# A gated cross-attention and local-attention stack on one core: the SyncE queue in order of production, and the MLP's middle part and output in another PSUM bank

## The chip, the cores and the metric

The kernel runs on one core of a Trainium2 chip. The metric is the device time of one execution in microseconds (us). All arithmetic that matters here is fp32. TensorE (PE) does the matmuls, ScalarE (ACT) and VectorE (DVE) read the PSUM banks, GpSimd (POOL) works on SBUF alone, and SyncE (SP) issues DMAs, one after the other and each behind the waits that stand ahead of it in its queue.

## The reference

The input `x` is 16 sequences of 128 tokens and 128 features. A gated cross-attention comes first (layer norm, 8 heads over a context of 128 tokens, output projection, `x += tanh(g) * ...`). Then a layer norm and a stack of six layers, whose result is added with a second gate. Each layer is

```
x = attn_layer(shift_tokens(x), Wqkv[i], ...) + x    # 16 heads of 64, windows of 32 that see themselves and the one before
x = ffn_layer(shift_tokens(x), ...) + x              # layer norm, (a * gelu(gate)) @ W2, 341 wide
```

`shift_tokens` moves the second half of the features by one token. In `attn_layer`, q and k are normalised per head and rotated; the softmax runs over 64 keys per query. Almost the whole time goes into the six layers.

## The kernel before

A tile is one sequence in one layer (128 tokens); there are 96 tiles `t`, 16 per layer, in 48 pairs `q`, 8 per layer (`NP`). Every engine runs its own written-out list of steps, `body(q)`, in which the steps of several pairs interleave: PE's body of pair q holds products of tiles 2q to 2q+2, scores of tiles 2q and 2q+1, and the output projections and the MLP of pairs that are up to two behind. The bodies of q = 3 to 45 are a loop, the others are unrolled. Steps are called by a name and an offset d: `attend(q, -1)` is the value product of tile 2q-1. One run of the body is called a turn here.

The order on PE near the change, in the middle of the body, is: `mlp_in(q-2, 2)` (third 85-wide chunk of the MLP's middle part, L1566), scores of the even tile, `mlp_in(q-2, 0)`, `mlp_in(q-2, 1)`, `turn_q`, the products `q1` and `k1` of the odd tile (L1457), `mlp_out(q-2)` (L1579), `attend(q, -1)` (first a one-column matmul, L1516, then 96 matmuls, L1524), `project(q, -2, 0)` (first quarter of the output product of an even tile, L1540), `turn_q`, the second quarter, a value product, the third quarter, the transposes of the probabilities, the product `q0` of the next even tile, the transposes of k, the last quarter, the product `k0`, transposes, and the scores of the odd tile (first matmul L1482). On VectorE the additions and products read those banks: `rope_products` (L1081, L1083) take two instructions for each of q and k, `gate` (L1166) multiplies the MLP's halves, and `add_mlp` (L1176) adds the MLP's output to the residual and writes the layer's `y`; in the body it stands behind the four rotary products of `q1` and `k1`. On ScalarE, `square` (L701) reads the same q and k banks, `copy_o` (L746) copies the two banks of a value product, and `copy_v` (L707) copies values.

There are eight PSUM banks of 512 fp32 columns. Two are for scores, two (`bank_t`) for transposes and two (`bank_a`) go round in turn among the steps of `A_ORDER` (products, value products of the odd heads, two of the MLP's chunks). `bank_o` holds the value products of the even heads. `bank_c` holds the output products of a pair (`project`), the shifted half for the layer norm, the third chunk of the MLP's middle part, and the MLP's output. `project` of an even tile therefore waits until `add_mlp` of the pair before has read `bank_c`:

```
pe.wait_ge(y_new, q + d // 2 + NP)
```

The windows of attention need values of 32 tokens before. `slot_v` copies them inside SBUF with four DMAs (L428, L429) from `vn` to the slot buffer `vs`, which shares its memory with `xpT`; it waits until ScalarE has copied the tile's second (odd-head) values, and `attend` waits for the four DMAs. SyncE also reloads the weights at each layer boundary, in `next_layer`. Its order is: the loads of `q0`, `k0`, `q1`, `k1`, the slot of the layer's last tile, the two value chunks, the slot of the next layer's first tile, then `wo` (waits for the last `project` of the old layer), `w1` (waits for the last `mlp_in`), `w2` (waits for the last `mlp_out`), and only then the slots from the next layer's second tile on.

Of the kernel before, what the change touches and what calls it, by code (L numbers as in the profile page):

```python
# [29 lines left out]
def gated_stack(nc, x_in, ctx_in, mask_in, g_x, g_f, w_src, b_src, w_tgt, b_tgt, w_out, b_out,  # L30
                w_qkv, q_scale, k_scale, w_o, ln_g, ln_b, w_1, b_1, w_2, b_2, rope, out):
    NB, T, D = x_in.shape
# [22 lines left out]
    with ExitStack() as ctx:  # L55
# [188 lines left out]
        def xm_turns(first, last):  # L244
# [8 lines left out]

        T_ORDER = [("x", 1), ("q0", 0), ("p0", -1), ("k0", 0), ("q1", 0), ("n0", -4), ("n1", -4), ("p1", -1),
                   ("k1", 0), ("x", 2), ("q0", 1), ("q1", 1), ("p0", 0), ("k0", 1), ("k1", 1), ("p1", 0)]

        A_ORDER = [("v1", -1), ("q1", 0), ("k1", 0), ("o", -2), ("v0", 0), ("v1", 0), ("q0", 1), ("k0", 1),
                   ("m0", -4), ("m1", -4), ("q1", 1), ("k1", 1), ("o", -1), ("v0", 1), ("q0", 2), ("k0", 2)]
# [105 lines left out]
        def _(sp):  # L364
# [15 lines left out]
            def load_qkv(c, layer):  # L380
                w = w_qkv[layer, :, 512 * c:512 * (c + 1)] if type(layer) is int else \
                    w_qkv[ds(layer, 1), :, 512 * c:512 * (c + 1)].rearrange("a k n -> (a k) n")
                sp.dma_start(wqkv[:, c, :], w).then_inc(w_c[c], 16)
# [44 lines left out]
                    sp.dma_start(vs[at, par, 0, :], vn[64 * (1 - s):64 * (1 - s) + 64, par, s, :]).then_inc(v_slotted[par], 16)  # L428
                    sp.dma_start(vs[at, par, 1, :], vn[32:96, par, s, :]).then_inc(v_slotted[par], 16)  # L429

            def reload(names, l):

                for n in names:
                    used = "v1" if n[0] == "v" else n
                    if n != "v1":
                        sp.wait_ge(A_filled[AR.bank(used, l * NP - 1, 1)], AR.after(used, l * NP - 1, 1))
                    load_qkv(CHUNK[n], l)

            def next_layer(l):

                reload(("q0", "k0", "q1", "k1"), l)
                slot_v(l * NP - 1, 1)
                reload(("v0", "v1"), l)
                slot_v(l * NP, 0)
                sp.wait_ge(wo_done, l * NP)
                load_wo(l)
                sp.wait_ge(A_filled[AR.bank("m1", l * NP - 1, 0)], AR.after("m1", l * NP - 1, 0))
                load_w1(l)
                sp.wait_ge(w2_done, l * NP)
                load_w2(l)  # L450

            for t in range(NB - 1):
                slot_v(0, t)
            with sp.Fori(1, L - 1) as l:
                next_layer(l)
                with sp.Fori(0, NP - 1) as j:
                    slot_v(l * NP + j, 1)
                    slot_v(l * NP + j, 2)
            next_layer(L - 1)
            for t in range(TS - NB + 1, TS):  # L460
                slot_v(0, t)
            for j in range(NG):
                sp.wait_ge(fin_done, j + 1)
# [136 lines left out]
        def _(act):  # L600
# [162 lines left out]
            def gelu(q, c):  # L763
                layer = q // NP
                act.wait_ge(M_read[1], 1)
                if c < 2:
                    b = AR.bank(f"m{c}", q, 0)
                    act.wait_ge(A_filled[b], AR.after(f"m{c}", q, 0))
                    src = bank_a[b]
                else:  # L770
                    act.wait_ge(mlp_c_filled, q + 1)
                    src = bank_c
                act.activation(uT[0:FS[c], c, :], src[0:FS[c], 2 * T:4 * T], ACT.Gelu,  # L773
                               bias=b1c[0:FS[c], 1, c, ds(layer, 1)]).then_inc(gelu_done, 1)

# [87 lines left out]
        def _(dve):  # L863
# [263 lines left out]
            def pair_of(q):  # L1127
                return ds((q % NP) * (2 * D), 2 * D)
# [32 lines left out]
            def gate(q, c):  # L1161
                layer = q // NP
                dve.wait_ge(gelu_done, FC * q + MLP_ORDER.index(c) + 1)
                b = AR.bank(f"m{c}", q, 0) if c < 2 else None
                src = bank_a[b] if c < 2 else bank_c
                ins = dve.scalar_tensor_tensor(uT[0:FS[c], c, :], src[0:FS[c], 0:2 * T], b1c[0:FS[c], 0, c, ds(layer, 1)],  # L1166
                                               uT[0:FS[c], c, :], ALU.add, ALU.mult)
                if c < 2:
                    ins.then_inc(A_read[b], 2)
                else:  # L1170
                    ins.then_inc(c_gated, 1)

            def add_mlp(q):
                dve.wait_ge(w2_done, q + 1)
                dve.wait_ge(xmb_ready, q + 1)
                dve.tensor_tensor(y[:, pair_of(q)], bank_c[:, 0:2 * D], xmb[:, :, :].rearrange("p b d -> p (b d)"),  # L1176
                                  ALU.add).then_inc(y_new, 1)
                if type(q) is int:
                    for j in range(NG):
                        if q == max(PAIRS - NP + NP // NG * (j + 1) - 1, 44):  # L1180
                            finish(j)
# [83 lines left out]
        def _(pe):  # L1265
# [235 lines left out]
            def turn_probs(q, d, g):  # L1501
                pe.wait_ge(P_normed, 2 * (2 * q + d) + g + 1)
                turns(f"p{g}", q, d, [probs[:, g, p, :, :].rearrange("p s n -> p (s n)") for p in range(PG)])

            def attend(q, d):


                par = d % 2
                b = AR.bank("o", q, d)
                due(pe, O_copied, 2 * q + d)  # L1510
                due(pe, A_read[b], 2 * AR.before("o", q, d))
                for bt, n in TR.latest(["p0", "p1"], q, d):
                    pe.wait_ge(T_copied[bt], TR.after(n, q, d))
                pe.wait_ge(v_slotted[par], 64 * (q + d // 2) + 64)

                pe.matmul(bank_o[:, 0:1], ident_b[:, :], ident_b[:, 0:1], start=True, stop=True)  # L1516
                rows = [[vn[0:64, par, 0, :], vs[0:64, par, 1, :], vs[0:64, par, 0, :]],
                        [vs[64:128, par, 0, :], vs[64:128, par, 1, :], vn[64:128, par, 1, :]]]
                for e in range(G * PG // 2):
                    for i, (queries, _) in enumerate(SEGMENTS):  # L1520
                        for s in range(2):
                            for o in range(2):
                                p = 2 * e + o
                                ins = pe.matmul([bank_o, bank_a[b]][s][64 * o:64 * o + 64, P * e + queries.start:P * e + queries.stop],  # L1524
                                                rows[s][i][:, HD * p:HD * p + HD], pT[64 * s:64 * s + 64, p // PG, p % PG, queries],
                                                start=True, stop=True)
                ins.then_inc(A_filled[b], 1)

            def project(q, d, k):

                i, n = d % 2, INNER // P
                if k == 0 and i == 0:
                    pe.wait_ge(w_ol, 64 * ((2 * q + d) // NB) + 64)
                    pe.wait_ge(y_new, q + d // 2 + NP)
                if k == 0:
                    pe.wait_ge(O_copied, 2 * q + d + 1)
                if k == 2:
                    pe.wait_ge(A_read[AR.bank("o", q, d)], 2 * AR.after("o", q, d))
                for c in (2 * k, 2 * k + 1):
                    ins = pe.matmul(bank_c[:, D * i:D * (i + 1)], oT[:, i, c, :], wo[:, c, :], start=(c == 0), stop=(c == n - 1))  # L1540
                if k == 3 and i == 1:
                    ins.then_inc(wo_done, 1)
# [12 lines left out]
            def mlp_in(q, c):  # L1555
                if c == FC - 1:
                    all_copied(["n0", "n1"], q, 0)
                    pe.wait_ge(w_1l, 16 * (q // NP) + 16)
                if c < 2:
                    b = AR.bank(f"m{c}", q, 0)  # L1560
                    due(pe, A_read[b], 2 * AR.before(f"m{c}", q, 0))
                    dst, done = bank_a[b], A_filled[b]
                else:
                    dst, done = bank_c, mlp_c_filled
                for i in range(2):
                    ins = pe.matmul(dst[0:FS[c], 2 * T * i:2 * T * (i + 1)], w1[:, FI * i + P * c:FI * i + P * c + FS[c]],  # L1566
                                    xnT2[:, :], start=True, stop=True)
                ins.then_inc(done, 1)

            def mlp_out(q):  # L1570
                b0, b1 = AR.bank("m0", q, 0), AR.bank("m1", q, 0)
                assert b0 != b1
                pe.wait_ge(A_read[b0], 2 * AR.after("m0", q, 0))
                pe.wait_ge(A_read[b1], 2 * AR.after("m1", q, 0))
                pe.wait_ge(c_gated, q + 1)
                pe.wait_ge(w_2l, 32 * (q // NP) + 32)
                for i in range(2):
                    for c in range(FC):
                        ins = pe.matmul(bank_c[:, D * i:D * (i + 1)], uT[0:FS[c], c, T * i:T * (i + 1)], w2[0:FS[c], c, :],  # L1579
                                        start=(c == 0), stop=(c == FC - 1))  # L1580
                ins.then_inc(w2_done, 1)

# [132 lines left out]
```

## Time and profile before

| | |
|---|---|
| median of 3 runs | 1943.53 us (1943.27, 1943.53, 1947.65) |
| the profiled execution | 1947.68 us, span 1945.9 us |
| mean granted TensorE clock | 0.964 of full speed |
| busy: PE, ACT, DVE, POOL | 89%, 79%, 79%, 72% of the span |
| a turn in the middle of a layer | 35.13 us |

Busy shares are those of the page of the profile; a busy engine may still be one that others do not wait for. The first 200 us or so are the cross-attention, the rest the six layers.

### The profile page before, as it was taken

The numbers are of one execution on the slowest core, as the hardware profiler recorded it, in microseconds if no ns is written. First come the engines' busy times: TensorE is split into PE (matmuls) and PEld (weight loads), VectorE is DVE, ScalarE is ACT, GpSimd is POOL, SyncE is SP. The second block draws the span as 40 slices with busy tenths as digits, with TensorE's granted clock in tenths as the row PEclk, the third lists the DMA queues.
The fourth block names the chain that finished last, engine by engine and source line by source line (L and its number), as shares of the span: only waits on it lengthen the run. The fifth ranks groups of instructions, "written<-read, shape, count | busy, mean of one in ns | idle before, by whom it ended". The sixth has DMA issues, their size and how long they took to land.

```text
span 1945.9 us, 79588 instructions
## 1 busy us (share of the span) xinstructions
PE 1731.0 (89%) x29908; PEld 1250.5 (64%) x29908; DVE 1531.5 (79%) x3204; ACT 1537.8 (79%) x5065; POOL 1395.6 (72%) x1094
## 2 busy tenths in 40 slices
PE   4886799999899999899999899999899999899996
PEld 3554566666666666666666666666666666666675
DVE  3775788888688888788888788888688888788893
ACT  2443788888788888788888688888788888788883
POOL 1002878888778788688788688787688787687881
PEclk9796899999899999999999899999899999999998
DMA  5000111012111012111111110111110111110111
GB/s 162 12 1 1 34 35 34 22 33 65 43 32 32 22 33 64 43 32 32 28 42 49 43 38 26 32 43 43 49 37 22 32 45 42 54 32 22 33 35 34
DMA packets 53749, 73.59 MB, mean 38 GB/s; under 512 B 9504, under 2 KB 22970, under 8 KB 53568
## 3 DMA queue, kind: packets, MB, share of 16 engines
q1 hardware_dynamic: 52524, 71.66, 13.4%
q10 hardware_dynamic: 1172, 1.21, 0.2%
q8 instruction: 35, 0.57, 0.1%
q14 instruction: 18, 0.15, 0.0%
HBM read 21.46 MB, written 1.05 MB: 12 GB/s over the span
## 4 chain that ended last, share of the span: by engine, by line
PE 47%; ACT 28%; issue 17%; DVE 5%; POOL 1%; SPq 1%; DMA 1%; DVEq 0%; ACTq 0%; POOLq 0%
PE bank L1457 20%; ACT probs L728 15%; PE bank L1438 8%; PE bank L1540 5%; PE bank L1524 4%; PE bank L1497 4%; PE bank L1579 3%; ACT oT L746 3%; DVE mx L1101 3%; ACT L773 3%; PE bank L1566 3%; ACT sq L701 2%; ACT xp L707 2%; ACT qT L712 1%; DVE uT L1166 1%
## 5 line engine op out<-in xcount | busy, mean ns | idle before, releaser
L1457 PE MATMUL bank<-wqkv,xsT 128*128 128x512 f32 x1152 | 613.5, 622 | 76.0 <-DVE uT L1166 29.2
L728 ACT ACTIVATE probs<-bank,nb,rs 128x64 f32<-128x64 f32 x1536 | 611.3, 440 | 4.3 <-DVE nb L1109 2.4
L522 POOL TENSOR_TENSOR rs<-ss,neghalf 128x8 f32<-128x8 f32 x192 | 316.2, 1647 | 95.8 <-DVE ss L1095 85.9
L510 POOL TENSOR_TENSOR qr<-rope_t,rope_u 128x512 f32<-128x512 f32 x192 | 250.6, 1305 | 174.9 <-ACT sq L701 174.9
L728 ACT ACTIVATION_READ_ACCUMULATOR probs<-bank,nb,rs 128x1 f32 x1536 | 371.5, 242 | 0.0
L701 ACT ACTIVATE sq<-bank 128x512 f32<-128x512 f32 x384 | 234.4, 610 | 106.6 <-DVE rope_u L1083 105.7
L534 POOL TENSOR_TENSOR rs<-ss,neghalf 128x8 f32<-128x8 f32 x192 | 316.3, 1648 | 0.0
L1081 DVE TENSOR_TENSOR rope_t<-bank,tabs 128x512 f32<-128x512 f32 x384 | 262.5, 684 | 68.1 <-PE bank L1457 68.1
L1457 PEld LDWEIGHTS bank<-wqkv,xsT 128*128 128x128 f32 x1152 | 178.8, 192 | 185.5 <-issue 108.0
L1092 DVE TENSOR_REDUCE ss<-sq 128x16 f32<-128x1024 f32 x192 | 233.6, 1217 | 65.6 <-ACT sq L701 62.1
L517 POOL TENSOR_TENSOR k<-rope_t,rope_u 128x512 f32<-128x512 f32 x192 | 249.2, 1298 | 35.7 <-ACT sq L701 35.4
L1540 PEld LDWEIGHTS bank<-wo,oT 128*128 128x128 f32 x1536 | 212.2, 195 | 83.5 <-issue 81.4
L1083 DVE TENSOR_TENSOR rope_u<-bank,tabs 128x512 f32<-128x512 f32 x384 | 260.9, 679 | 0.0
L1540 PE MATMUL bank<-wo,oT 128*128 128x128 f32 x1536 | 233.7, 281 | 0.0
L528 POOL TENSOR_TENSOR kr<-k,rs 128x512 f32<-128x512 f32 x192 | 200.1, 1042 | 29.4 <-POOL rs L522 27.8
L1116 DVE COPY pT<-bank 128x512 f32<-128x512 f32 x192 | 132.1, 688 | 97.8 <-PE bank L1438 84.9
L707 ACT ACTIVATE xp<-bank 128x512 f32<-128x512 f32 x192 | 131.3, 684 | 77.1 <-PE bank L1457 77.0
L1524 PE MATMUL bank<-pT,xp 64*64 64x64 f32 (+1 forms) x3072 | 160.9, 232 | 0.0
L1524 PE MATMUL bank<-pT,xpT 64*64 64x32 f32 (+1 forms) x6144 | 158.3, 221 | 0.0
L1566 PE MATMUL bank<-xnT,w 128*128 128x256 f32 (+1 forms) x576 | 154.3, 398 | 1.0 <-ACT xnT L760 1.0
L1524 PEld LDWEIGHTS bank<-pT,xpT 64*64 64x64 f32 x6144 | 147.5, 140 | 0.0
L1497 PEld LDWEIGHTS bank<-kT,qT 64*32 64x32 f32 x12288 | 138.9, 105 | 9.1 <-issue 4.0
(153 smaller groups left out, 3189.2 us busy)
## 6 DMA issues: line engine op xcount, KB each, us to landing
xpT<-xp SPq DMA_DIRECT2D x384, 128.0 KB, 2.4
wqkv<-in_L_ffn_Wqkv SPq DMA_DIRECT2D x36, 256.0 KB, 2.8
wo<-in_L_ffn_Wo SPq DMA_DIRECT2D x24, 128.0 KB
ctx_g<-in_ctx SPq DMA_DIRECT2D x4, 512.0 KB, 5.5
w<-in_L_ffn_W SPq DMA_DIRECT2D x6, 341.0 KB, 2.9
mask_r<-in_mask_BxS_fk ACTq DMA_DIRECT2D x1, 1024.0 KB
out<-x SPq DMA_DIRECT2D x4, 256.0 KB, 3.5
w<-in_L_ffn_W SPq DMA_DIRECT2D x6, 128.0 KB
```

What stands on the lines that cost most here:

```text
L510: pool.tensor_tensor(qr[:, g, :], tc_[:, 0, :], uc[:, 0, :], ALU.add).then_inc(summed, 1)
L517: pool.tensor_tensor(k0[:, :], tc_[:, 1, :], uc[:, 1, :], ALU.add).then_inc(summed, 1)
L522: pool.tensor_tensor(rs[:, par, g, 1, :], ss[:, g, 1, :], neghalf[:, :], ALU.pow).then_inc(k_norm, 1)
L534: pool.tensor_tensor(rs[:, par, g, 0, :], ss[:, g, 0, :], neghalf[:, :], ALU.pow).then_inc(q_norm, 1)
L701: act.activation(sq[:, w, :], bank_a[b][:, :], ACT.Square).then_inc(A_read[b], 1)
L728: ins = act.activation(probs[:, g, p, s, :], bank_s[s][:, c:c + SLOTS], ACT.Exp, bias=nb[:, g, p, s:s + 1], scale=rs[:, par, g, 0, h:h + 1 ...
L1081: dve.tensor_tensor(tc_[:, w, :].rearrange("p (h d) -> p h d", d=HD), src.rearrange("p (h d) -> p h d", d=HD), tabs[:, 2 * w, ds(layer, 1) ...
L1083: dve.tensor_tensor(uc[:, w, :].rearrange("p (h s d) -> p h s d", s=2, d=HD // 2), src.rearrange("p (h s d) -> p h s d", s=2, d=HD // 2)[: ...
L1092: dve.tensor_reduce(ss0[:, :, :], sq[:, :, :].rearrange("p w (h d) -> p w h d", d=HD), AX_X, ALU.add).then_inc(ss_sum, 1)
L1457: pe.matmul(bank_a[b][:, :], xsT[:, d % 2, :], rhs, start=True, stop=True).then_inc(A_filled[b], 1)
L1524: ins = pe.matmul([bank_o, bank_a[b]][s][64 * o:64 * o + 64, P * e + queries.start:P * e + queries.stop], rows[s][i][:, HD * p:HD * p + HD ...
L1540: ins = pe.matmul(bank_c[:, D * i:D * (i + 1)], oT[:, i, c, :], wo[:, c, :], start=(c == 0), stop=(c == n - 1))
```

## The change

SyncE: the steps are issued in the order in which their data are produced. The slots of the next layer's first tiles go between the weight loads, and the two loads of the value weights go ahead of the slot of the old layer's last tile.

PE, ScalarE and VectorE: the third chunk of the MLP's middle part and the MLP's output use `bank_o` in place of `bank_c`. A list `O_ORDER` gives the order in which `bank_o` is used, and `take_o` waits for the reader of the use before: `copy_o` behind a value product, `gate` behind the chunk, `add_mlp` behind the output. `project` of an even tile no longer waits for `add_mlp`, but for `xn_ready` (the layer norm of the pair before). No step is moved on PE, ScalarE, VectorE or GpSimd.

```diff
+        O_ORDER = [("o", -2), ("m2", -4), ("out", -4), ("o", -1)]
...
             def next_layer(l):
-                reload(("q0", "k0", "q1", "k1"), l)
-                slot_v(l * NP - 1, 1)
-                reload(("v0", "v1"), l)
-                slot_v(l * NP, 0)
-                sp.wait_ge(wo_done, l * NP)
-                load_wo(l)
...
+                reload("q0", l)
+                slot_v(l * NP - 1, 0)
+                reload("k0", l)
+                reload("q1", l)
+                reload("k1", l)
+                reload("v0", l)
+                slot_v(l * NP - 1, 1)
+                slot_v(l * NP, 0)
+                slot_v(l * NP, 1)
+                reload_wo(l)
+                slot_v(l * NP + 1, 0)
+                reload_w1(l)
+                reload_w2(l)
+                slot_v(l * NP + 1, 1)
...
+            def take_o(q, name, d):
+
+                i = next(i for i, (n, e) in enumerate(O_ORDER) if n == name and (e - d) % 2 == 0)
+                by, d0 = (d - O_ORDER[i][1]) // 2, 0
+                while True:
+                    i -= 1
+                    if i < 0:
+                        i, d0 = len(O_ORDER) - 1, d0 - 2
+                    n, e = O_ORDER[i]
+                    e += d0 + 2 * by
+                    if type(q) is not int or 0 <= 2 * q + e < TS:
+                        break
+                    if 2 * q + e < -4:
+                        return
+                if n == "o":
+                    pe.wait_ge(O_copied, 2 * q + e + 1)
+                elif n == "m2":
+                    pe.wait_ge(c_gated, q + e // 2 + 1)
+                else:
+                    pe.wait_ge(y_new, q + e // 2 + NP + 1)
...
             def attend(q, d):
-                due(pe, O_copied, 2 * q + d)
+                take_o(q, "o", d)
...
             def project(q, d, k):
-                    pe.wait_ge(y_new, q + d // 2 + NP)
+                    pe.wait_ge(y_new, NP)
+                    due(pe, xn_ready, q + d // 2)
...
             def mlp_in(q, c):
-                    dst, done = bank_c, mlp_c_filled
+                    take_o(q, "m2", 0)
+                    dst, done = bank_o, mlp_c_filled
...
             def mlp_out(q):
+                take_o(q, "out", 0)
-                        ins = pe.matmul(bank_c[:, D * i:D * (i + 1)], uT[0:FS[c], c, T * i:T * (i + 1)], w2[0:FS[c], c, :],
+                        ins = pe.matmul(bank_o[:, D * i:D * (i + 1)], uT[0:FS[c], c, T * i:T * (i + 1)], w2[0:FS[c], c, :],
```

In `gelu`, `gate` and `add_mlp` the bank that is read changes in the same way from `bank_c` to `bank_o`. `reload("v0", l)` waits for the last value product of the old layer and loads both value chunks. The SyncE loops around `next_layer` are shortened to match.

## Rows read from the trace of the kernel before

**Rows 1.** The page: busy time, share of the span and instructions of each engine

```profile
PE 1731.0 (89%) x29908; PEld 1250.5 (64%) x29908; DVE 1531.5 (79%) x3204; ACT 1537.8 (79%) x5065; POOL 1395.6 (72%) x1094
```

**Rows 2.** The chain that ended last, in order of time: start us, us, what

```profile
516.99 1.98 PE bank L1457 x4
523.42 2.40 DMA xpT<-xp
526.13 2.72 PE bank L1524 x96
560.33 1.98 PE bank L1457 x4
...
700.93 1.98 PE bank L1457 x4
704.44 1.53 PE bank L1524 x96
...
736.06 1.98 PE bank L1457 x4
...
1673.09 1.98 PE bank L1457 x4
...
1715.06 1.98 PE bank L1457 x4
```

**Rows 3.** The waits: who waited for whom, total us, times, longest us

```profile
PE bank L1516 <- DMA xpT<-xp: 27.8, 5, 5.7
```

**Rows 4.** Timeline of SyncE's queue, first boundary: start us, us, instruction

```profile
521.56 0.53 SPq L428 DMA_DIRECT2D xpT<-xp  x1
```

**Rows 5.** Timeline, an ordinary turn: start us, us, instruction [idle before <-releaser]

```profile
700.93 1.98 PE L1457 MATMUL bank<-wqkv,xsT 128*128 128x512 f32 x4 [0.70 <-DVE uT L1166]
...
703.58 0.60 ACT L701 ACTIVATE sq<-bank 128x512 f32<-128x512 f32 x1 [0.21 <-DVE rope_u L1083]
...
704.28 0.16 PE L1516 MATMUL bank<-ident_b 128*128 128x1 bf16 x1
...
704.58 0.41 DVE L1176 TENSOR_TENSOR y<-bank,xmb 128x256 f32 x1
...
708.08 1.14 ACT L746 ACTIVATE oT<-bank 128x512 f32<-128x512 f32 x2
708.20 0.61 PE L1540 MATMUL bank<-wo,oT 128*128 128x128 f32 x4
...
709.40 1.12 PE L1457 MATMUL bank<-wqkv,xsT 128*128 128x512 f32 x2
...
711.04 0.71 ACT L707 ACTIVATE xp<-bank 128x512 f32<-128x512 f32 x1
...
711.79 1.12 PE L1457 MATMUL bank<-wqkv,xsT 128*128 128x512 f32 x2
...
713.19 0.17 PE L1482 MATMUL bank<-ident_b 128*128 128x1 bf16 x1
...
716.62 0.60 ACT L707 ACTIVATE xp<-bank 128x512 f32<-128x512 f32 x1 [1.39 <-PE bank L1457]
```

**Rows 6.** Timeline of PE, the turn of the first boundary

```profile
525.96 0.16 PE L1516 MATMUL bank<-ident_b 128*128 128x1 bf16 x1 [5.65 <-DMA xpT<-xp]
...
533.09 0.61 PE L1540 MATMUL bank<-wo,oT 128*128 128x128 f32 x4
...
533.97 1.02 PE L1457 MATMUL bank<-wqkv,xsT 128*128 128x512 f32 x2
...
537.45 0.17 PE L1482 MATMUL bank<-ident_b 128*128 128x1 bf16 x1
```

**Rows 7.** Busy us by window: PE, PEld, DVE, ACT, POOL, PEclk, DMA, GB/s

```profile
526.00:533.00 7.00, 7.00 (x111) 6.09 (x112) 0.00 (x0) 3.20 (x11) 2.25 (x2) 0.50 0.19 56
700.00:735.00 35.00, 32.75 (x606) 23.71 (x604) 29.47 (x62) 30.50 (x99) 28.61 (x23) 1.00 0.16 45
```

**Rows 8.** Timeline of PE, attend of an even tile

```profile
721.70 0.17 PE L1516 MATMUL bank<-ident_b 128*128 128x1 bf16 x1 [0.20 <-issue]
```

More of the change, by code:

```diff
@@ L429, in slot_v, with reload, reload_wo, reload_w1 @@
                     sp.dma_start(vs[at, par, 1, :], vn[32:96, par, s, :]).then_inc(v_slotted[par], 16)
[L431 to L439, printed above, removed]
-                reload(("q0", "k0", "q1", "k1"), l)
-                slot_v(l * NP - 1, 1)
-                reload(("v0", "v1"), l)
-                slot_v(l * NP, 0)
+            def reload(n, l):
+                used = "v1" if n[0] == "v" else n
+                sp.wait_ge(A_filled[AR.bank(used, l * NP - 1, 1)], AR.after(used, l * NP - 1, 1))
+                load_qkv(CHUNK[n], l)
+                if n[0] == "v":
+                    load_qkv(CHUNK["v1"], l)
+            def reload_wo(l):
                 sp.wait_ge(wo_done, l * NP)
                 load_wo(l)
+            def reload_w1(l):
                 sp.wait_ge(A_filled[AR.bank("m1", l * NP - 1, 0)], AR.after("m1", l * NP - 1, 0))
                 load_w1(l)
+            def reload_w2(l):
                 sp.wait_ge(w2_done, l * NP)
                 load_w2(l)
-            for t in range(NB - 1):
+            def next_layer(l):
+                reload("q0", l)
[12 more added lines that the diff above has]
+                slot_v(l * NP + 1, 1)
+            for t in range(NB - 2):
                 slot_v(0, t)
@@ L455, in _ @@
                 next_layer(l)
-                with sp.Fori(0, NP - 1) as j:
-                    slot_v(l * NP + j, 1)
-                    slot_v(l * NP + j, 2)
+                with sp.Fori(0, (NB - 2 - 4) // 2) as j:
+                    slot_v(l * NP + j, 4)
+                    slot_v(l * NP + j, 5)
             next_layer(L - 1)
-            for t in range(TS - NB + 1, TS):
+            for t in range(TS - NB + 4, TS):
                 slot_v(0, t)
@@ L771, in gelu @@
                     act.wait_ge(mlp_c_filled, q + 1)
-                    src = bank_c
+                    src = bank_o
                 act.activation(uT[0:FS[c], c, :], src[0:FS[c], 2 * T:4 * T], ACT.Gelu,
@@ L1164, in gate @@
                 b = AR.bank(f"m{c}", q, 0) if c < 2 else None
-                src = bank_a[b] if c < 2 else bank_c
+                src = bank_a[b] if c < 2 else bank_o
                 ins = dve.scalar_tensor_tensor(uT[0:FS[c], c, :], src[0:FS[c], 0:2 * T], b1c[0:FS[c], 0, c, ds(layer, 1)],
@@ L1175, in add_mlp @@
                 dve.wait_ge(xmb_ready, q + 1)
-                dve.tensor_tensor(y[:, pair_of(q)], bank_c[:, 0:2 * D], xmb[:, :, :].rearrange("p b d -> p (b d)"),
+                dve.tensor_tensor(y[:, pair_of(q)], bank_o[:, 0:2 * D], xmb[:, :, :].rearrange("p b d -> p (b d)"),
                                   ALU.add).then_inc(y_new, 1)
```

## The prediction

> **What bounds the kernel now.** I read the page's busy shares first [rows 1]: TensorE (PE) is busy 89% of the span and no other engine is above 79%, so a wait of PE is expensive wherever the other engines do not also have slack. Then the chain of work in order of time [rows 2]. The reader is to see a ring: the same four products of L1457 return every 35.13 us (700.93 to 736.06), one turn of the loop body. Five times the ring takes longer. The first long turn is 516.99 to 560.33, 43.34 us, and the last is 1673.09 to 1715.06, 41.97 us; the five excesses over 35.13, read from the same view in the same way, are 8.21, 6.90, 7.93, 8.44 and 6.84 us, together 38.3 us. These are the layer boundaries. The waits [rows 3] name the cause: PE's `attend` (its first matmul is L1516) waits five times, 27.8 us in all, for DMAs that write `xpT`, which is the slot buffer `vs`. At the first boundary the slot DMAs that it waits for are issued only from 521.56 us on, with the last one landing at 525.82 [rows 2, 4]; SyncE came to them only after the loads of `w2`, which wait for `mlp_out` of the layer that ends. So 5.65 us are the wait itself [rows 6]. The rest is a slower restart: the granted clock of TensorE in 526 to 533 us is 0.50, against 1.00 in an ordinary turn [rows 7], that is 1.2 in place of 2.4 GHz, after PE had stood idle for those 5.65 us.
>
> Third, one ordinary turn, instruction by instruction [rows 5]. There PE goes from the products at 700.93 over `mlp_out` (L1579) and the odd tile's `attend` (from 704.28) to the scores (L1482 at 713.19), and the chain of work stays on PE all that way.
>
> **The SyncE order.** The new `next_layer` issues each slot in the order in which its values are produced. The slot of tile 16l+1, the one that is late at each boundary, now stands ahead of the loads of `wo`, `w1` and `w2`, and waits only for the copy of that tile's odd values, first thing on ScalarE in the same turn. It needs about 4.3 us from its first issue to its last landing (521.56 to 525.82) [rows 2, 4], and from that copy at a turn's head (716.62 + 0.60) to the odd `attend` of the same turn (704.28 + 35.13 = 739.41) there are 22 us [rows 5]; so I cost the stall at zero afterwards. If the cover were gone, the price is the 38.3 us of now. The other moved steps: the slot of tile 16l-2 goes behind the load of `q0`, with nearly a whole turn of room; the loads of both value chunks go ahead of the slot of tile 16l-1, so they become earlier, and that slot later by two issues, again most of a turn ahead of its `attend`; `wo` goes behind one more slot; `w1` and `w2` move by at most one slot that was produced before. Number and bytes of the DMAs stay. Gain: 38.3 us.
>
> **The bank.** `mlp_in` of the third chunk and `mlp_out` now write `bank_o`. Three waits change. `mlp_in` waits for `copy_o` of the even tile: nothing, since it waits already for `copy_xn`, which stands behind `copy_o` on ScalarE. `project` of an even tile waits for `xn_ready` in place of `add_mlp`: PE passed that `xn_ready` in `turn_xn` of the same turn, and it did not wait for `add_mlp` before, because that addition ended at 704.99 [rows 5] and `project` comes behind the 1.53 us of `attend` (704.44 to 705.97) [rows 2]. Neither cost nor gain. But the odd tile's `attend`, right behind `mlp_out`, writes `bank_o`, and must now wait until `add_mlp` (L1176) has read it. Behind `attend` on PE stand all the projections, products and transposes of the rest of the turn, and ScalarE, VectorE and GpSimd behind those.
>
> The delay, in an ordinary turn [rows 5]: `add_mlp` runs 704.58 to 704.99, since on VectorE it stands behind the four rotary products of the two new products. From a release to the first matmul of `attend` takes about 0.10 us: now the square L701, which frees the other bank that `attend` writes, ends at 704.18 and the matmul starts at 704.28; after the DMA landing at 525.82 it started at 525.96, 0.14 us [rows 2, 6]. So `attend` would start at 705.09 in place of 704.28: 0.81 us late.
>
> A page of the Trainium skill speaks against the edit: Perfetto Trace Analysis, section "Optimizing Tensor Performance", Matmuls, wants independent matmul groups in different PSUM banks, so that the evacuation of one overlaps the next. With only the reading itself exposed (0.41 us and a release of 0.10), `attend` would be 0.51 us late, and by what follows that would cost nothing: 1905 us. The row shows 0.81 us, because the reader itself is late.
>
> What is late next is not the whole 0.81 us. Between the projection at 708.20 and the scores at 713.19 an ordinary turn needs 4.99 us [rows 5]. In the boundary turn, where PE comes late and the clock is full again, the same instructions take 533.09 to 537.45, 4.36 us [rows 6]. The difference, 0.63 us, is time in which PE now waits for ScalarE without a named wait: `q0` of the next tile starts at 709.40, just after ScalarE's second `copy_o` freed its bank at 709.22, and `k0` at 711.79, just after the value copy ended at 711.75 [rows 5]; each then also runs 0.10 us longer (1.12 against 1.02 us for the two matmuls [rows 5, 6]). Those copies don't move: `copy_o` starts at 708.08, and `attend` would end at 705.97 + 0.81 = 706.78 [rows 2, 5]. So a PE that arrives 0.81 us late meets both banks already free, and is 0.81 - 0.63 = 0.18 us late at the scores, and from there the whole ring is.
>
> How often: there are 48 pairs (6 layers of 8) and as many `add_mlp`; the last has no `attend` behind it, and I leave out five more at the two ends of the stack, where the turns are not full. That is 42, the five boundaries among them, which become ordinary: 42 x 0.18 = 7.6 us.
>
> Bounds of the disputed costs. The release could be followed by the remaining waits of `attend` one by one: the even tile's `attend` spends 0.20 us on its waits with nothing to wait for [rows 8], which makes 1.01 us late, 0.38 at the scores, 42 x 0.38 = 16 us. The extra wait in `project` may cost as much as one of these, about 0.1 us a turn, 4 us more. Below: all of it swallowed, 0. I take 7.6 us, by the two measured releases.
>
> **The sum.** The profiled execution took 1947.68 us (span 1945.9 and 1.8 around it). 1947.7 - 38.3 + 7.6 = 1917.0. The median of the runs shown is 4.15 us lower than the profiled execution, 1943.53; the same sum gives 1912.8, so 1913 us.
>
> **The rivals.** A1, *not swallowed*: the copies of ScalarE move with PE, and the 0.81 us go round the ring in full: 42 x 0.81 = 34 us, or 47 x 0.81 = 38 us, which gives 1939 to 1943, no change. For it: PE has no named wait there. Against it: the boundary's 4.36 us [rows 6]. Chance 0.11.
>
> A2, *swallowed altogether*: `attend` is late, but the ring is not: 1905. For it: only 0.18 us are wanting. Against it: it needs a delay under 0.63 us, and the addition alone ends 0.71 us after the present start of `attend` [rows 5]. Chance 0.12.
>
> A3, *slower, by the clock*: the new hole of 0.8 us comes about 4 us behind the hole of 0.70 us in front of the products [rows 5], and the granted clock falls each turn. Price: in the boundary turn the way from `attend` to the scores took 537.45 - 525.96 = 11.49 us against 713.19 - 704.28 = 8.91 [rows 5, 6], 2.58 us; `attend`'s 96 matmuls alone went from 1.53 to 2.72 us [rows 2]. 47 x 2.58 = 121, which gives 2034. It decides from 0.78 us a turn on ((38.3 - 7.6 + 5.8) / 47). Against it: the hole of 0.70 us leaves the clock at 1.00 [rows 7]. Chance 0.05. The Trainium skill, "TensorE: Matmul & The Clock Gate", section "A second HAM failure mode: psum-queue depth-cycling", tells of such small holes between groups that made the clock swing; no such swing stands in an ordinary turn here.
>
> A4, *the stall stays*: something else on SyncE ahead of the late slot waits as long, so that the order does not do what it is for: 1943.5 + 37 x 0.18 = 1950, slower. Against it: every wait ahead of that slot is for something produced earlier. Chance 0.05.
>
> **How the numbers follow.** My forecast (stall gone, 0.1 to 0.5 us a turn back) has 0.65, A2 0.12, A1 0.11, A3 0.05, A4 0.05, 0.02 for the rest. Faster by over 0.3% (5.8 us, about what a measurement here can tell from nothing) are the forecast and A2: 0.78. No change: A1 and half of the rest, 0.12. Slower: 0.10. The range must hold the forecast and A2: from 1903 (A2, less 2 us) to 1943.5 - 38.3 + 20 = 1925, and 4.4 us more for the spread of the runs of before (1943.27 to 1947.65): 1930.
>
> **What would show it.** The wait of L1516 for `xpT` is gone and the five long turns are as long as the others; L1516 of odd tiles starts about 0.1 us after L1176 ends, with an idle time of about 0.8 us put down to VectorE's `y`; the way from L1540 at 708.20 to L1482 shrinks to about 4.4 us, `q0` and `k0` running 1.02 us; the turn is 35.3 us. A turn of 35.9 us would show A1, a granted clock under 1.00 in ordinary turns A3. The forecast is wrong if the delay of `attend` also moves ScalarE's copies, or if the wait for `add_mlp` is passed later than 0.3 us after its end.

## The result and the profile after

The changed kernel takes 1914.07 us (median of 4 runs, 1910.39 to 1918.7) beside 1943.4 us before (4 runs, 1943.09 to 1947.65): ratio 0.9845, 95% interval 0.9819 to 0.9872. The profiled execution took 1912.75 us, span 1910.9. (Of the experiment with the late addition below only the longest execution, a slow one of 2001.22 us, was profiled, so single turns are read from it and not its time.)

Page of the changed kernel, the row that answers to [rows 1]:

```profile
PE 1692.5 (89%) x29908; PEld 1231.9 (64%) x29908; DVE 1511.6 (79%) x3204; ACT 1535.9 (80%) x5065; POOL 1395.3 (73%) x1094
```

The same 29908 matmuls keep PE busy for 38.5 us less. Two of the reasons are seen below: the restarts at half the clock are gone, and products that were held back in the middle of an ordinary turn no longer are. `attend`'s one-column matmul is now L1554, its 96 matmuls L1562, the products L1474, `project` L1579, `add_mlp` L1193, the scores' first matmul L1499.

Waits of PE, changed kernel: who waited for whom, total us, times, longest us.

```profile
PE bank L1554 <- DVE y L1193: 37.2, 47, 0.8
```

The wait for `xpT` [rows 3] is gone. In its place `attend` waits 47 times for the MLP's addition `y`, 0.8 us each.

The chain that ended last, changed kernel: start us, us, what.

```profile
304.17 1.53 PE bank L1562 x96
342.57 1.53 PE bank L1562 x96
377.91 1.53 PE bank L1562 x96
...
519.12 1.53 PE bank L1562 x96
554.44 1.53 PE bank L1562 x96
...
1789.89 1.53 PE bank L1562 x96
```

From 377.91 to 1789.89 lie 40 turns, 35.30 us each. The first boundary's turn (519.12 to 554.44) is 35.32 us, where it was 43.34 [rows 2]; the four others are ordinary too. One turn, 304.17 to 342.57, took 38.40 us: that is no boundary, and I come back to it at the end.

SyncE's queue at the first boundary, changed kernel: start us, us, instruction.

```profile
496.00 0.47 SPq L429 DMA_DIRECT2D xpT<-xp  x1
...
497.80 0.60 SPq L430 DMA_DIRECT2D xpT<-xp  x1
499.07 3.07 SPq L390 DMA_DIRECT2D wo<-in_L_ffn_Wo  x4
...
518.88 0.29 SPq L399 DMA_DIRECT2D w<-in_L_ffn_W  x1
```

The slot DMAs of tile 16l+1 go out from 496.00 us on, 23 us ahead of the `attend` that reads them (519.12), and in front of the weight loads; before, they came after them [rows 4].

An ordinary turn of the changed kernel, timeline: start us, us, instruction [idle before <-releaser].

```profile
691.35 1.98 PE L1474 MATMUL bank<-wqkv,xsT 128*128 128x512 f32 x4 [0.70 <-DVE uT L1183]
...
695.00 0.41 DVE L1193 TENSOR_TENSOR y<-bank,xmb 128x256 f32 x1
...
695.48 0.18 PE L1554 MATMUL bank<-ident_b 128*128 128x1 bf16 x1 [0.80 <-DVE y L1193]
...
698.50 1.14 ACT L763 ACTIVATE oT<-bank 128x512 f32<-128x512 f32 x2
...
699.41 0.61 PE L1579 MATMUL bank<-wo,oT 128*128 128x128 f32 x4
...
700.29 1.02 PE L1474 MATMUL bank<-wqkv,xsT 128*128 128x512 f32 x2
...
701.46 0.70 ACT L724 ACTIVATE xp<-bank 128x512 f32<-128x512 f32 x1
...
702.47 1.02 PE L1474 MATMUL bank<-wqkv,xsT 128*128 128x512 f32 x2
...
703.77 0.17 PE L1499 MATMUL bank<-ident_b 128*128 128x1 bf16 x1
```

Read it against [rows 5] by distances from the products that open the turn (691.35 now, 700.93 before). The projection comes 0.79 us later than it did (8.06 against 7.27 us after the products). ScalarE's copies have not moved at all: `copy_o` at 7.15 us in both, the value copy at 10.11 us in both. The scores come 0.16 us later (12.42 against 12.26). So of 0.79 us, 0.63 vanish between projection and scores, and the two products there now run 1.02 us each, where they ran 1.12.

Busy us by window, changed kernel: PE, PEld, DVE, ACT, POOL, PEclk, DMA, GB/s. The second is the first boundary's restart, the third an ordinary turn; the first belongs to the end of this text.

```profile
316.00:320.00 4.00, 3.82 (x9) 2.25 (x10) 3.14 (x6) 1.71 (x7) 0.77 (x1) 0.57 0.01 2
526.00:533.00 7.00, 6.50 (x159) 4.38 (x159) 5.85 (x11) 4.04 (x14) 3.37 (x4) 1.00 0.07 16
690.00:725.00 35.00, 32.07 (x604) 23.47 (x603) 28.79 (x61) 30.28 (x99) 28.46 (x23) 1.00 0.16 45
```

At the boundary the granted clock is 1.00 where it was 0.50 [rows 7], that is 2.4 in place of 1.2 GHz, and it is 1.00 in an ordinary turn with the new hole of 0.80 us.

### The profile page after: what moved, and what is told of

Its sections match the earlier page's. It is cut to its first block, busy times and chain, and to the rows that moved or that the text cites. A ratio compares the mean times of both kernels' runs of the same rounds, so it can differ in the third digit from the quotient of the medians.

```text
span 1910.9 us, 79671 instructions
## 1 busy us (share of the span) xinstructions
PE 1692.5 (89%) x29908; PEld 1231.9 (64%) x29908; DVE 1511.6 (79%) x3204; ACT 1535.9 (80%) x5065; POOL 1395.3 (73%) x1094
## 4 chain that ended last, share of the span: by engine, by line
PE 42%; ACT 28%; issue 19%; DVE 9%; POOL 1%; DVEq 1%; ACTq 0%; POOLq 0%
PE bank L1474 17%; ACT probs L745 15%; PE bank L1455 8%; PE bank L1579 5%; PE bank L1562 4%; PE bank L1514 4%; DVE mx L1118 3%; ACT oT L763 3%; ACT L790 3%; PE bank L1606 3%; ACT sq L718 2%; DVE rope_t L1098 2%; ACT xp L724 2%; ACT qT L729 1%; DVE rope_u L1100 1%
## 5 line engine op out<-in xcount | busy, mean ns | idle before, releaser
L1474 PE MATMUL bank<-wqkv,xsT 128*128 128x512 f32 x1152 | 605.0, 615 | 73.4 <-DVE uT L1183 30.0
L1474 PEld LDWEIGHTS bank<-wqkv,xsT 128*128 128x128 f32 x1152 | 178.9, 192 | 168.2 <-issue 95.9
L1579 PEld LDWEIGHTS bank<-wo,oT 128*128 128x128 f32 x1536 | 208.6, 192 | 82.8 <-issue 80.9
L1579 PE MATMUL bank<-wo,oT 128*128 128x128 f32 x1536 | 230.0, 278 | 0.1
L545 POOL TENSOR_TENSOR kr<-k,rs 128x512 f32<-128x512 f32 x192 | 200.2, 1042 | 29.4 <-POOL rs L539 27.8
L1562 PE MATMUL bank<-pT,xp 64*64 64x64 f32 (+1 forms) x3072 | 154.9, 228 | 0.0
L1562 PE MATMUL bank<-pT,xpT 64*64 64x32 f32 (+1 forms) x6144 | 152.4, 217 | 0.0
L1118 DVE TENSOR_REDUCE mx<-bank 128x8 f32<-128x512 f32 x192 | 123.1, 681 | 33.0 <-PE bank L1514 33.0
```

What stands on the lines that cost most here:

```text
L1474: pe.matmul(bank_a[b][:, :], xsT[:, d % 2, :], rhs, start=True, stop=True).then_inc(A_filled[b], 1)
```

## The experiments

Where a loop time is given, it is the time from the odd `attend` of the fourth turn to that of the 45th, 41 turns: 1479.4 us before, 1447.3 in the changed kernel. It leaves out the cross-attention, the tail and the ends of the stack.

**One edit without the other.** From the changed kernel the bank edits are taken back, and the SyncE order stays:

```diff
-                    src = bank_o
+                    src = bank_c
...
-                take_o(q, "o", d)
+                due(pe, O_copied, 2 * q + d)
...
-                    pe.wait_ge(y_new, NP)
-                    due(pe, xn_ready, q + d // 2)
+                    pe.wait_ge(y_new, q + d // 2 + NP)
...
-                        ins = pe.matmul(bank_o[:, D * i:D * (i + 1)], uT[0:FS[c], c, T * i:T * (i + 1)], w2[0:FS[c], c, :],
+                        ins = pe.matmul(bank_c[:, D * i:D * (i + 1)], uT[0:FS[c], c, T * i:T * (i + 1)], w2[0:FS[c], c, :],
```

> The SyncE order of the change alone; the third chunk and the MLP's output stay in bank_c, as before. My theory (the order gives 38.3 us, the bank takes some 7 back): turns of 35.13 to 35.15 us, also at the five boundaries, 1905 us. Rival (the bank takes part in the gain): 1914 or more, turns of 35.3 us or long ones at the boundaries.

Measured: 1905.1 us (1902.9 to 1905.71, 5 runs), ratio to before 0.9802 (0.9781 to 0.9823). Its chain:

```profile
341.79 1.53 PE bank L1562 x96
...
1360.87 1.53 PE bank L1562 x96
```

That is 29 turns of 35.14 us, the turn of before. Loop 1440.8 us, 6.5 us under the changed kernel: the bank edits cost 0.16 us a turn.

The other way round, the kernel before with the bank edits alone (the lines above with their signs changed, and `take_o`):

> The bank of the change alone; SyncE's order as before. My theory: the five waits for the slots stay, and each of the 37 ordinary turns is 0.15 to 0.18 us longer, 35.3 us: 1943.4 + 6 to 7 = 1949 to 1950 us. Rival A1 (nothing is swallowed): 35.9 us a turn, 1973 us. Rival A2 (all swallowed): 35.14 us a turn, 1943 us.

Measured: 1955.44 us (1952.3 to 1958.29, 6 runs), ratio 1.0067 (1.0048 to 1.0087), slower than before. Waits and chain of this kernel:

```profile
PE bank L1538 <- DVE y L1177: 33.2, 42, 0.8
PE bank L1538 <- DMA xpT<-xp: 27.7, 5, 5.6
```

```profile
483.01 1.53 PE bank L1546 x96
523.08 2.71 PE bank L1546 x96
560.35 1.53 PE bank L1546 x96
595.64 1.53 PE bank L1546 x96
630.98 1.53 PE bank L1546 x96
```

The five stalls stand, 27.7 us beside 27.8 before, and the two ordinary turns shown take 35.29 and 35.34 us. In the loop the bank edits cost 4.4 us here and 6.5 with the new order, so the gain of the order does not hang on them. But the time is 5 to 6 us above what was expected. The same kernel run once more:

> The bank alone once more, for a second profile: its median was 1955, 5 to 6 us above my 1949 to 1950, of which the first profile shows 3 us in the stretch behind the last attend, at a lower granted clock. My theory: the turns of the loop repeat (41 turns in 1483.8 us) and only the start and the end vary. Rival: the turns themselves vary by some us.

Measured: 1952.35 us, loop 1485.6 us, 6.2 over before (the first execution's loop was 1483.8, 4.4 over). The loop accounts for 4 to 6 us of the 12 between the medians. The loops of the two executions differ by 1.8 us, which lie in the five boundary turns (2.2 us longer together the second time) and not in the ordinary ones. In the first profile another 3 us lay in the tail (26.9 us against 23.9), but not in the second (23.1). What the rest of the excess is stays open.

**Which part of the order matters.** In the kernel before, only the late slot goes ahead of the weight loads (the loops behind `next_layer` are shortened to match):

```diff
                 slot_v(l * NP, 0)
+                slot_v(l * NP, 1)
                 sp.wait_ge(wo_done, l * NP)
```

> The kernel before with one step moved on SyncE: the slot of the next layer's second tile goes ahead of the loads of wo, w1 and w2. All other steps of SyncE, and the banks, as before. My theory: this one step carries the whole gain of the order, 1905 us, turns of 35.14 us at the boundaries too. Rival (the earlier value weights and the other slots carry part): more than 1909 us, with boundary turns over 35.5 us.

Measured: 1907.32 us (1905.19 to 1910.31, 5 runs), ratio 0.9812 (0.9791 to 0.9833); loop 1440.9 us, no wait of `attend` for `xpT`. The first boundary's turn in its chain, 35.13 us:

```profile
521.26 1.53 PE bank L1526 x96
556.39 1.53 PE bank L1526 x96
```

One moved step is the whole gain of the order: 1479.4 - 1440.9 = 38.5 us.

**Where the bank's cost sits.** In the changed kernel, PE's list gets `project` ahead of `attend`, so that PE has work while the addition is awaited:

```diff
-                if on(q, -1):
-                    attend(q, -1)
                 if on(q, -2):
                     project(q, -2, 0)
+                if on(q, -1):
+                    attend(q, -1)
```

> The changed kernel, with the first quarter of the even tile's output product (4 matmuls, 0.44 us) put ahead of the odd tile's attend on PE, into the hole in which attend waits for the addition. My theory: PE is then late by 0.79 - 0.44 = 0.35 us behind attend, under the 0.63 us that it can be late for nothing: turns of 35.14 us, 1905 us. Rival (each us that attend starts late is paid): attend starts no earlier, turns stay at 35.3 us, 1914 us.

Measured: 1905.21 us (1902.38 to 1906.36, 5 runs), ratio 0.9801 (0.9779 to 0.9823). Timeline of a turn:

```profile
692.04 0.61 PE L1579 MATMUL bank<-wo,oT 128*128 128x128 f32 x4
...
692.54 0.41 DVE L1193 TENSOR_TENSOR y<-bank,xmb 128x256 f32 x1
693.00 0.18 PE L1554 MATMUL bank<-ident_b 128*128 128x1 bf16 x1 [0.35 <-DVE y L1193]
...
697.35 1.12 PE L1474 MATMUL bank<-wqkv,xsT 128*128 128x512 f32 x2
```

The hole shrinks from 0.80 to 0.35 us, the product further on is held by ScalarE again (1.12 us), and the loop takes 1441.7 us, 35.17 a turn.

Of the two uses that moved, only the third chunk stays in `bank_o`; the output goes back to `bank_c`:

```diff
-        O_ORDER = [("o", -2), ("m2", -4), ("out", -4), ("o", -1)]
+        O_ORDER = [("o", -2), ("m2", -4), ("o", -1)]
```

> SyncE's new order, and of the bank's part only the third chunk in bank_o; the MLP's output stays in bank_c, and project waits for the addition as before. My theory (only the output's bank makes attend wait): no idle time of L1516's counterpart before VectorE's y, turns of 35.14 us, 1905 us. Rival (any further user of bank_o delays it): turns of 35.2 us or more, 1909 us or more.

Measured: 1905.17 us (1902.42 to 1910.73, 4 runs), ratio 0.9797 (0.9774 to 0.982); loop 1440.4 us. Waits of `attend`:

```profile
PE bank L1554 <- issue: 11.3, 47, 1.8
```

No wait for `y` is left: the chunk costs nothing, the output alone makes the 0.16 us.

**How a delay turns into time.** The theory says that `attend` has a reserve of 0.63 us a turn. First a delay inside it: the kernel with the order alone, whose odd `attend` also waits for the last rotary product of `k1`:

```diff
                 due(pe, O_copied, 2 * q + d)
+                if d == -1 and on(q, 1):
+                    pe.wait_ge(A_read[AR.bank("k1", q, 1)], 2 * AR.before("k1", q, 1) + 1)
```

> SyncE's new order alone (banks as before), with the odd tile's attend made to wait for the second rotary product of k1 on VectorE, the instruction just ahead of the addition; no more work. attend then starts about 0.4 us later than without it. My theory: 0.4 is under the 0.63 us that PE may be late, so turns stay at 35.14 us and the time at 1905, with an idle time of about 0.4 us before attend's first matmul. Rival (delays are paid from the first on): 35.5 us a turn, 1922 us.

Measured: 1909.02 us (1906.55 to 1911.38, 4 runs), ratio 0.9825 (0.98 to 0.985). A turn's timeline:

```profile
692.19 1.98 PE L1474 MATMUL bank<-wqkv,xsT 128*128 128x512 f32 x4 [0.66 <-DVE uT L1183]
...
695.98 0.18 PE L1556 MATMUL bank<-ident_b 128*128 128x1 bf16 x1 [0.47 <-DVE rope_u L1100]
...
704.46 0.17 PE L1499 MATMUL bank<-ident_b 128*128 128x1 bf16 x1
```

PE stands still for 0.47 us in each turn, and the scores come 12.27 us after the products, as before (12.26). The loop is 1440.4 us: nothing of the delay arrives. (The median is 4 us over the kernel without it. Of the two profiled executions this one is 1.2 us longer, all of it outside the loop; where the rest of the 4 us lies no trace shows.)

Then a delay beyond the reserve. In the changed kernel VectorE clears 128x512 numbers of a spare tile behind `add_mlp`, and the odd `attend` waits for that too:

```diff
                                   ALU.add).then_inc(y_new, 1)
+                dve.memset(spare[:, :], 0.0).then_inc(y_late, 1)
...
                     pe.wait_ge(y_new, q + e // 2 + NP + 1)
+                    pe.wait_ge(y_late, q + e // 2 + 1)
```

> The changed kernel, with one more VectorE instruction, a fill of 128x512 of a tile that nothing reads, right behind the addition, and the odd tile's attend waiting for it as well. VectorE idles 1.25 us there, so nothing else moves. My theory: the 0.63 us are used up, so each us that attend starts later is paid in full: if the fill takes f us, each turn is longer by f, about 0.3 to 0.7, and the time is 1914 + 42 f, 1927 to 1943. Rival (another reserve lies behind): less than half of that.

Measured: 1966.72 to 2001.22 us (4 runs), ratio 1.0143 (1.0099 to 1.0187). Far over what was expected. Waits, then the chain, then two windows:

```profile
PE bank L1558 <- DVE spare L1197: 63.6, 46, 1.4
```

```profile
648.10 1.53 PE bank L1566 x96
685.62 1.53 PE bank L1566 x96
723.14 1.53 PE bank L1566 x96
...
1284.49 1.53 PE bank L1566 x96
1320.40 1.53 PE bank L1566 x96
```

```profile
687.00:691.00 4.00, 4.00 (x26) 3.21 (x19) 1.27 (x4) 4.00 (x17) 3.68 (x4) 0.57 0.00 0
1298.00:1320.00 22.00, 19.18 (x315) 13.53 (x313) 20.00 (x45) 20.19 (x66) 20.01 (x16) 1.00 0.17 46
```

There are two kinds of turn. In six of the loop's 41, such as 1284.49 to 1320.40, the clock stays at 1.00, and the turn is 35.9 us, which is what the theory gives. In the other 35 the turn is 37.5 us: PE, after its hole of 1.39 us, is granted 0.57 of the full clock in 687 to 691 us, although it is busy all that time, and 1.6 us more are lost. This is the mechanism of rival A3, come to life at a hole that the ordinary turns of the change do not have. The hole is 1.39 us in the turns of both kinds, so what decides between them is open. The three other executions took 1966.72 to 1981.06 us; from the two turn lengths I estimate some 18 to 26 of the longer turns in them, but none of the three was profiled.

So the same with a smaller fill (128x64, 112 ns in place of 485):

```diff
+                dve.memset(spare[:, 0:64], 0.0).then_inc(y_late, 1)
```

> As e6_addition_later, but the extra fill is of 128x64, an eighth. In e6 the fill took 0.485 us and the hole in front of attend grew from 0.80 to 1.39 us, so 0.10 of the growth is the passing of one more semaphore; here I expect a fill of about 0.11 us and a hole of about 1.0 us. My theory after e6 (beyond the reserve each us is paid in full, and e6's 37.5 us a turn is 35.9 plus a fall of the granted clock in most turns): 35.5 us a turn, the granted clock 1.00 in the middle of the loop, 1914 + 42 x 0.2 = 1922 us. Rival (the fall of the clock begins with any hole longer than the changed kernel's): turns of 37 us or more.

Measured: 1917.01 us (1916.2 to 1922.2, 4 runs), ratio 0.986 (0.9836 to 0.9884), beside 1947.28 for the kernel before, run with it. Waits and an ordinary turn's window:

```profile
PE bank L1558 <- DVE spare L1197: 42.1, 46, 0.9
```

```profile
690.00:725.00 35.00, 31.90 (x603) 23.35 (x602) 28.72 (x63) 30.20 (x98) 28.32 (x23) 1.00 0.16 45
```

The clock stays at 1.00, the turns are 35.44 us. The hole grew by 0.12 us, about the length of the fill, where 0.20 was expected; so the loop is 5.5 us longer than that of the changed kernel (1452.8 us) in place of some 8, and the median 5 us under the expected 1922. Together the runs give the price of a hole ahead of `attend`. What arrives is the turn less 35.14 us (the turn without a hole, from the kernel with the order alone); the rest of the hole is swallowed:

| kernel | hole, us | turn, us | arrives | swallowed |
|---|---|---|---|---|
| wait in the reserve | 0.47 | 35.12 | 0 | 0.47 |
| the change | 0.80 | 35.30 | 0.16 | 0.64 |
| small fill | 0.92 | 35.44 | 0.30 | 0.62 |
| large fill, the six turns with the clock at 1.00 | 1.39 | 35.88 | 0.74 | 0.65 |

## Why the prediction was right, and which terms were off

**The order.** Predicted: five stalls gone, 38.3 us. Shown by the order alone (loop 38.6 us shorter) and by the one moved slot (38.5). The restart at half clock went with the stall, and nothing else on SyncE took its place, so A4 is refuted.

**Who is late.** Predicted: the odd `attend` waits for `add_mlp`, which is itself late on VectorE, and starts 0.81 us late with a release of 0.10 us. Measured: `y` ends at 695.41 and the matmul starts at 695.48, a release of 0.07. From products to `attend` it is 4.13 us against 3.35 [rows 5], 0.78 us late. That term was over-sized by 0.03.

**What is swallowed.** Predicted 0.63 us, from the boundary turn's 4.36 us between projection and scores [rows 6]. Measured 4.36 us (699.41 to 703.77), and 0.62 to 0.65 in three kernels with different holes. ScalarE's copies keep their place, so PE meets free banks. A1 (nothing swallowed, 35.9 us a turn) is refuted; A2 (all swallowed) holds for a hole of 0.47 us, not for 0.80.

**What arrives.** Predicted 0.18 us a turn, 7.6 us over 42. Measured 0.16 (the 0.03 of the release), and 6.5 us in the loop's 41 turns. Neither the remaining waits of `attend` nor the extra one in `project` added anything: the upper bound of 0.38 us was not needed. The experiment with the chunk alone confirms that the cost belongs to the output, not to the chunk; that with `project` first, that it is PE's idleness and not the shared bank as such. The Trainium skill (Perfetto Trace Analysis, section "Optimizing Tensor Performance", Matmuls) wants the bank that is being read apart from the one that the next group writes, and by that the output's old bank was the better place; the runs agree, with those 0.16 us a turn.

**The clock.** A3 did not come: 1.00 in ordinary turns at holes of 0.80 and 0.92 us. At 1.39 us, 0.59 more than the change's, it did, in 35 of 41 turns of the one execution profiled. Of the Trainium skill, the page "TensorE: Matmul & The Clock Gate", section "A second HAM failure mode: psum-queue depth-cycling", tells of short idle gaps between groups of matmuls that make the clock swing between its levels; the trace of that one kernel agrees (0.57 in 687 to 691 us), that of the changed kernel's ordinary turns does not (1.00). The rival's own price was mis-sized all the same: 1.6 us a turn beside its 2.58.

**The sum.** On the profiled executions 1917.0 was predicted and 1912.75 came. By stages, from the two traces: the loop is 32.1 us shorter (38.6 less 6.5), the three turns ahead of it 2.9 longer, the last turns and the tail 0.8 shorter, and the start up to the first odd `attend` 5.0 shorter, 35.0 of span in all. The start and the early turns had no step in the sum: neither follows the change, as the last section shows. The medians give 29.3 us faster (1943.4 - 1914.07) against a predicted 30.7. That the median came within 1.1 us of the forecast 1913 is in part luck: the start alone differs by 5 us between executions, nearly as much as the whole cost of the bank. Between the change and the order alone, the loops differ by 6.5 us, the whole profiled executions by 7.0 and the medians by 9.0; the last 2 us stand in no trace and are open.

The change as a whole is thus a gain and a small loss. The order alone, the chunk alone in `bank_o`, and the change with `project` first all reach 1905 us and are faster than both kernels.

## What to carry to other kernels

When a step must wait for a reader of its bank, price the wait by when that reader gets its turn on its own engine, not by how long it reads. Then look behind the step for reserve that no wait names: a turn in which the engine comes late for another reason shows how much of a delay is swallowed, here 0.63 us, and a product that runs longer than its twin elsewhere marks the place. And in a queue shared by transfers, order by when each one's data are ready: one early slot behind one late weight load cost 38 us here, over five boundaries.

## What the runs showed beside that

Executions differ ahead of the loop. The first odd `attend` came at 231 us in five of the profiled executions (the changed kernel's among them) and at 236 to 237 in six (that of before among them), also with the same code in that stage. Most of the 5 us are made where the clock comes back, between about 50 and 65 us; here are 50 to 60 us, first the kernel before and then the changed one:

```profile
50.00:60.00 10.00, 9.93 (x67) 6.50 (x68) 7.50 (x15) 5.73 (x30) 0.00 (x0) 0.50 0.00 1
```

```profile
50.00:60.00 10.00, 9.76 (x76) 6.10 (x72) 8.32 (x23) 7.14 (x36) 0.86 (x1) 0.83 0.00 1
```

PE is busy nearly all the time in both; the granted clock is 0.50 in the one and 0.83 in the other, after a stretch of 10 us in which PE was busy for 5.54 us in both. The kernel with the bank edits alone had the early start once and the late one the other time.

The changed kernel's long turn at 304 us is the clock too: PE is idle for 1.40 us from 313.97 on, and in 316 to 320 us the granted clock is 0.57 (window above).

```profile
315.37 0.33 PE L1514 MATMUL bank<-kT,qT 64*32 64x64 f32 x11 [1.40 <-issue]
```

The order alone, `project` first and the chunk alone show such an early turn as well, and the bank edits alone in one of two executions; the kernel before, the one moved slot and all three delays (the wait in the reserve, the small and the large fill) show no fall at this place. So it follows neither edit. The length of this hole tells the two groups apart: it is 1.28 to 1.80 us in the five executions with the fall, and 0.88 to 1.14 us in the six without. That fits the holes ahead of `attend`, where 1.39 us brought the fall in most turns and 0.92 us in none. Why the hole is longer in some executions, also of the same kernel (1.39 and 1.14 us with the bank edits alone), is open.
